# Six-stage decoder on eight cores: the state-space scan laid out as (state, 8 channels), its exponents from 32-row matmuls, and all call orders rewritten

## The chip, the cores and the metric

The program runs on one Trainium2 chip, on all 8 of its cores, each with four of the 32 sequences. The cores share nothing. The time is the device time of the slowest core in microseconds (us).

## The reference, cut to what matters

Six blocks follow each other, each as `x = layernorm(x + f(x))`: rotary linear attention, a 16-head cross attention with an MLP, a mixture of 8 experts (top 2), the state-space layer, one more cross attention, and three 16-leaf trees whose outputs are query, key and value of an attention. Rows are 128 wide and a sequence has 128 steps. The state-space layer is the one that is rewritten:

```python
x_in = x @ w_in                                   # u, 128 channels
dt_low, Bm, Cm = split(x_in @ w_x, [64, 16, 16])  # 16 states
dt = softplus(dt_low @ w_dt + b_dt) * (DT_MAX - DT_MIN) + DT_MIN
A = -exp(A_log)                                   # (128 channels, 16 states)
dA = dt[:, :, None] * A
inp = einsum('bdn,bn,bd->bn', dA, B, u)           # summed over the channels
h = exp(dA) * h + inp[:, None, :]                 # along the 128 steps
y = einsum('bdn,bn->bd', h, C) + Dp * u
```

## The kernel before

**Halves.** A core works on two halves, h = 0 and h = 1, of two sequences each (G = 2, T = G * 128 = 256 columns). Each half goes through all six blocks; half 0 is ahead, half 1 fills its gaps. Each half owns four PSUM banks (`P[h][0..3]`, 128 x 512 f32).

**Order.** Every engine has its own stream of calls such as `ssm_scan(0, 3)`, and the order of the calls is written out by hand for each engine at the end of its block. The engine takes them in exactly that order. A call waits on counting semaphores, so a call that waits holds back everything behind it on its engine.

**State-space layer, per half.** `ssm_in` (L411) makes the step size, u and the rows of B and C from the transposed input. ScalarE and VectorE turn the first into softplus (`ssm_abs`, `ssm_exp`, `ssm_log`, `ssm_relu`, `ssm_softplus`). `ssm_inp` (L418) sums over the channels into 16 rows, which are multiplied with B; then inputs and C are split into three bf16 parts (`split_i`, `split_c`, `ssm_c`), so that bf16 matmuls can copy them exactly. The 128 partitions of the scan are the channels. Eight steps p follow, each with two states side by side in 512 columns: `ssm_decay` (two calls on ScalarE, L1079) writes exp(dt * A) for one state each, with scale and bias per channel; `ssm_state` (L426) spreads the input row and the C row of the two states over the 128 partitions with four matmuls; `ssm_scan` (L841) runs the recurrence on VectorE; `ssm_hc` (L848) multiplies with C out of PSUM. GpSimd adds up six of the eight products (`ssm_acc`, L1197), `ssm_out` (L449) turns and adds this sum and the last two products in PSUM by 24 matmuls with the identity (L462 counts 48 instructions in both halves), and `ssm_sum` (L852) adds the residual.

**What stands around it.** While half 0 is in its scan, VectorE also finishes the first cross attention of half 1, and later its expert sum (`moe_combine`, L789). While half 1 is in its scan, TensorE works on the trees of half 0: per leaf chunk k a `tree_hidden` (L516, f32), a `tree_mask` (L522, bf16) and a `tree_leaves` (L534 or L542, f32), with a relu alternating between ScalarE (L1106) and VectorE (L884). The trees of half 1 and the last attention come after that. `ssm_in(1)` can only start after half 1's expert sum and its layernorm.

**f32 matmuls** appear as two instructions each (a 128x256 one as `x2`), bf16 ones as one.

Of the kernel before, what the change touches and what calls it, by code (L numbers as in the profile page):

```python
# [7 lines left out]
ALU = mybir.AluOpType  # L8
# [21 lines left out]
SUMMED = 6  # L30
HC = 4
# [12 lines left out]
             ("sdp", 1), ("sel_first", 2 * 128), ("fnode", 128), ("fnb", 1), ("fb1", NK)],  # L44
}
PACK_OF = {name: pack for pack, fields in PACKS.items() for name, _ in fields}
BITS = [("sel3", NS * 128), ("leafmask", NK * 128), ("leafmiss", 3 * 128)]
# [12 lines left out]
def decoder(nc, t, out):  # L60
    with ExitStack() as ctx:
# [39 lines left out]
        sbdt, salog, sdp, sel_first = const("sbdt"), const("salog"), const("sdp"), const("sel_first", NS)  # L101
# [3 lines left out]
        sel3 = bits[:, column_of(BITS, "sel3")].bitcast(BF16).rearrange("p (n m) -> p n m", n=NS)  # L105
# [10 lines left out]
        swbc_in = sb("swbc_in", [D, 32 + NS])  # L116
        arate = sb("arate", [D, NS])
        aslope, abase = sb("aslope", [D, NS]), sb("abase", [D, NS])
# [14 lines left out]
        def part(room, at, n=T, rows=128):  # L133
# [23 lines left out]
        uT, za, sp, spu = (part(pt_room, i * T) for i in range(4))  # L157
        yacc = part(pt_room, 4 * T, 2 * T)
        ic = part(pt_room, 6 * T, 2 * T, NS)
        icr = part(attn_room, 0, 2 * T, NS)  # L160
        icm = halves("icm", [NS, 2 * T], BF16)
        ic3 = halves("ic3", [128, 2 * T], BF16)
        bsb = part(attn_room, 2 * T, T, NS)
        four = [scan_room[:, h * 16 * T:(h + 1) * 16 * T] for h in range(HALVES)]
        bara, hs = ([[f[:, (i * 2 + s) * 2 * T:(i * 2 + s + 1) * 2 * T] for s in range(2)] for f in four] for i in range(2))
        hc = [[f[:, (4 + s) * 2 * T:(5 + s) * 2 * T] for s in range(HC)] for f in four]
# [15 lines left out]
        zeros_set, bara_zero, rates_ready, arate_ready, b2_ready, bias_ready = (  # L182
            sem("zeros_set"), sem("bara_zero"), sem("rates_ready"), sem("arate_ready"), sem("b2_ready"), sem("bias_ready"))
# [30 lines left out]
        SP_Z, SP_U, SP_BC = 1, 2, 3  # L214
        TD_BITS, TD_VALUES = 1, 2
# [24 lines left out]
        def _(pe):  # L240
# [170 lines left out]
            def ssm_in(h):  # L411
# [912 lines left out]
```

## Time and profile before

| | |
|---|---|
| median of 3 runs | 195.76 us (195.49 to 196.62) |
| the profiled execution | 195.34 us, span of its slowest core (core 0) 193.8 us |
| spans of the 8 cores | 187.8 to 193.8 us |
| TensorE (PE) busy | 165.7 us (85%), 1054 matmul instructions |
| VectorE (DVE) busy | 118.8 us (61%) |
| ScalarE (ACT) busy | 74.3 us (38%) |
| GpSimd (POOL) busy | 34.4 us (18%) |
| input | 11.79 MB, landed by about 43 us |

The 1.5 us between the span and the device time lie outside the first and the last instruction. PE, DVE, ACT and POOL are the four compute engines; PEld is the weight load of TensorE, which overlaps its matmuls. A line of the timeline merges instructions of one source line that follow each other; its duration reaches to the end of the last one, and the duration of a matmul contains the time in which it drains while the next one already runs. The distance from one start to the next is therefore what a matmul occupies. A granted clock of 1.0 is 2.4 GHz, 0.5 is 1.2 GHz.

### The profile page before, as it was taken

How to read it: one execution, taken by the hardware profiler on the slowest of the kernel's cores; microseconds unless marked ns; L12 is line 12 of the kernel's file. 1: busy time of each engine (PE TensorE's matmuls, PEld its weight loads, DVE VectorE, ACT ScalarE, POOL GpSimd, SP SyncE). 2: the span in 40 equal slices, each digit the busy share in tenths (PEclk: the TensorE clock that was granted, in tenths of full speed). 3: DMA queues.
4: the chain of work that ended last, by engine and by line, in shares of the span. 5: the costliest groups of instructions: out<-in, count | busy, mean ns of one | idle time of the engine just before them, and what ended most of it. 6: DMA issues, size and time to landing. Idle time of an engine off the chain costs nothing.

```text
span 193.8 us, 3728 instructions; the slowest of 8 cores (187.8 to 193.8 us)
## 1 busy us (share of the span) xinstructions
PE 165.7 (85%) x1054; PEld 119.7 (62%) x1054; DVE 118.8 (61%) x301; ACT 74.3 (38%) x187; POOL 34.4 (18%) x42
## 2 busy tenths in 40 slices
PE   6729999999999959857799458998999999999970
PEld 6408866777775633533595343565787877777850
DVE  0077539668767984897856954599864433212344
ACT  0402523534435036775212246667503543132312
POOL 8144370010000002045600102025611000000000
PEclk9995899999999997985559965899999999999997
DMA  4899999920000000000000000000000000000001
GB/s 107 227 315 336 330 323 350 345 112 0 3 0 0 5 0 0 3 0 2 2 0 2 0 5 0 0 0 0 3 0 2 3 2 0 0 3 0 0 3 54
DMA packets 2771, 12.29 MB, mean 63 GB/s; under 512 B 224, under 2 KB 1248, under 8 KB 1984
## 3 DMA queue, kind: packets, MB, share of 16 engines
q1 hardware_dynamic: 2752, 12.05, 19.5%
q8 instruction: 10, 0.16, 0.4%
q14 instruction: 9, 0.07, 0.1%
HBM read 11.79 MB, written 0.26 MB: 62 GB/s over the span
## 4 chain that ended last, share of the span: by engine, by line
PE 62%; DVE 18%; issue 10%; DMA 4%; ACT 2%; DVEq 1%; SPq 1%; POOL 1%; ACTq 0%; POOLq 0%
PE bank L516 10%; PE bank L334 7%; PE bank L534 6%; PE bank L462 4%; DMA pack_attn_mix<-in_attn_mix 4%; PE bank L542 4%; PE bank L378 3%; PE bank L342 3%; DVE experts L841 3%; DVE ln_r L789 3%; PE bank L522 3%; DVE experts L848 2%; PE bank L354 2%; PE bank L259 2%; PE bank L447 2%
## 5 line engine op out<-in xcount | busy, mean ns | idle before, releaser
L516 PE MATMUL bank<-xT,trees 128*128 128x256 f32 x96 | 29.0, 386 | 0.0
L884 DVE TENSOR_SCALAR experts<-bank,pack_scan 128x256 f32<-128x256 f32 x24 | 11.5, 481 | 18.5 <-PE bank L522 18.2
L841 DVE TENSOR_TENSOR_SCAN experts<-experts,bank 128x512 f32<-128x512 f32 x16 | 19.3, 1214 | 2.1 <-PE bank L439 1.8
L1106 ACT ACTIVATE experts<-bank,pack_scan 128x256 f32<-128x256 f32 x24 | 11.3, 473 | 23.6 <-PE bank L522 23.5
L1079 ACT ACTIVATE experts<-pt,abase,aslope 128x254 f32<-128x254 f32 x32 | 17.7, 591 | 6.9 <-DVE experts L841 6.8
L534 PE MATMUL bank<-experts,trees 128*128 128x256 f32 x64 | 19.8, 390 | 0.6 <-DVE experts L884 0.5
L1197 POOL TENSOR_TENSOR pt<-pt,experts 128x512 f32<-128x512 f32 x12 | 15.2, 1269 | 28.1 <-DVE experts L848 28.1
L516 PEld LDWEIGHTS bank<-xT,trees 128*128 128x128 f32 x96 | 17.4, 194 | 2.7 <-issue 0.8
L334 PE MATMUL bank<-kblk,qrow 128*128 128x512 f32 x32 | 16.9, 613 | 0.5 <-DVE qrow L710 0.5
L998 ACT ACTIVATE pt<-bank 128x512 f32<-128x512 f32 x16 | 9.5, 597 | 14.4 <-PE bank L354 7.9
L715 DVE TENSOR_REDUCE mx<-bank 128x4 f32<-128x512 f32 x16 | 10.9, 684 | 4.5 <-PE bank L334 4.4
L522 PE MATMUL bank<-node_bits,pack_bits 128*128 128x256 bf16 x48 | 12.9, 272 | 0.0
L534 PEld LDWEIGHTS bank<-experts,trees 128*128 128x128 f32 x64 | 9.6, 190 | 4.2 <-issue 2.5
L721 DVE TENSOR_TENSOR attn_room<-bank,mx 128x512 f32<-128x512 f32 x16 | 11.0, 689 | 1.7 <-DVE mx L715 0.9
L447 PE MATMUL bank<-ic,pack_bits 128*128 128x256 bf16 x32 | 7.2, 313 | 4.0 <-DVE experts L848 3.9
L848 DVE TENSOR_TENSOR experts<-experts,bank 128x512 f32<-128x512 f32 x16 | 10.6, 666 | 0.1
L342 PE MATMUL bank<-pack_attn_in,attn_room 128*128 128x128 f32 x64 | 9.8, 276 | 0.5 <-DVE attn_room L721 0.4
L342 PEld LDWEIGHTS bank<-pack_attn_in,attn_room 128*128 128x128 f32 x64 | 7.4, 142 | 4.4 <-issue 4.3
L542 PE MATMUL bank<-trees,experts 128*128 128x128 f32 x64 | 10.1, 281 | 0.0
L661 DVE TENSOR_SCALAR x<-ln_r,ln_mv,ln_rs 128x128 f32<-128x128 f32 x20 | 6.0, 346 | 5.6 <-ACT ln_rs L954 5.4
L378 PEld LDWEIGHTS bank<-experts 128*128 128x128 f32 x64 | 8.2, 191 | 1.8 <-issue 1.4
L542 PEld LDWEIGHTS bank<-trees,experts 128*128 128x128 f32 x64 | 8.5, 191 | 1.4 <-issue 0.4
(192 smaller groups left out, 292.4 us busy)
## 6 DMA issues: line engine op xcount, KB each, us to landing
experts<-in_experts SPq DMA_DIRECT2D x2, 2048.0 KB, 19.6
trees<-in_trees SPq DMA_DIRECT2D x1, 3072.0 KB, 33.5
pack_bits<-in_bits SPq DMA_DIRECT2D x1, 1376.0 KB, 25.3
pack_heads<-in_heads SPq DMA_DIRECT2D x1, 643.5 KB, 9.9
pack_attn_mix<-in_attn_mix SPq DMA_DIRECT2D x1, 640.0 KB, 7.7
pack_mlp<-in_mlp SPq DMA_DIRECT2D x1, 521.0 KB, 11.5
pack_scan<-in_scan SPq DMA_DIRECT2D x1, 461.5 KB, 22.6
xin<-in_x SPq DMA_DIRECT2D x2, 128.0 KB, 3.4
```

What stands on the lines that cost most here:

```text
L334: MM(P[h][2 + u % 2][:], cols(qrow[h][:, r, :], b), kblk[h][:, b].rearrange("p j m -> p (j m)"), start=True, stop=True).then_inc(s_ps[h], 1)
L342: m = TR(cols(P[h][1], j), shifted[u % 3][h][:, j, :], ident)
L378: m = MM(cols(P[h][0], e), w_in, w_out, start=(c == 0), stop=(c == HID // 128 - 1))
L516: MM(P[h][k % 2][:, 0:T], fw1[:, f, c, :], xT[h][:], start=True, stop=False)
L522: MM(P[h][k % 2][:, 0:T], leafmask[:, k, :], node_bits[h][:], start=False, stop=True).then_inc(hid_ps[h], 1)
L534: m = MM(bank[:, 0:T], fw2[:, f, c, :], x, start=False, stop=(c == CH - 1))
L542: m = MM(cols(bank, b), cols(x, b), fw2[:, f, c, :], start=False, stop=(c == CH - 1), skip_group_check=True)
L841: V.tensor_tensor_scan(hs[h][p % 2], bara[h][p % 2], P[h][p % 2][:], 0.0, ALU.mult, ALU.add).then_inc(hs_ready[h], 1)
L848: V.tensor_tensor(hc[h][p % HC], hs[h][p % 2], P[h][2 + p % 2][:], ALU.mult).then_inc(hc_ready[h], 1)
L884: V.tensor_scalar(hid[h][k % 4], P[h][k % 2][:, 0:T], fb1[:, k:k + 1], 0.0, ALU.add, ALU.max).then_inc(hid_dve[h], 1)
L1079: A(by_seq(bara[h][p % 2][:, i * T:(i + 1) * T])[:, :, 1:], by_seq(sp[h])[:, :, 1:], ACT.Exp, scale=aslope[:, n:n + 1], bias=abase[:, n:n ...
L1197: Q.tensor_tensor(yacc[h], yacc[h], hc[h][p % HC], ALU.add).then_inc(y_acc[h], 1)
```

## The change

The scan's partitions become (16 states, 8 channels) for one group of 8 channels; 128 channels are 16 such groups, taken two at a time in 512 columns, again in eight units per half. The same B and C then serve every unit.

- Exponents: `ssm_rates` (PE) multiplies 32 rows of dt with a masked matrix `adec` (32 rows x 128 columns), f32, 256 columns, twice per unit; `ssm_decay` then is one exp of 128x508 out of PSUM per unit. The 32 rows are those of strip g = u % 4; both matmuls of a unit use the same strip.
- Input: `ssm_inp` is one f32 matmul with `arep`; `ssm_ic` multiplies it with B and writes the result twice into bank `P[h][2]`, where all eight scans read it. The splits into bf16 parts and the `sel` tables (0.52 MB of `bits`, 0.13 MB of `scan`) are gone, and so is `ssm_state`.
- `ssm_hc` multiplies with C from SBUF, in place. `ssm_acc` on GpSimd is gone.
- Output: `ssm_gather` (PE, 8 f32 matmuls of 128 rows x 32 columns, twice per half) sums over the states; `ssm_y` adds D*u, `ssm_turn` transposes back (2 instructions).
- Buffers: three decay buffers (`RATES`), five state buffers (`STATES`); `ssm_scan(h, 5)` and later wait for `ssm_gather(h, 0)`.
- Constants: `lanes` (DVE), `scan_masks` and `scan_weights` (POOL) build the masks on the chip.
- All call orders are rewritten.

```diff
-            def ssm_state(h, p):  ...
-            def ssm_out(h, n):  ...
+                MM(P[h][1][:, 0:T], arep[:], dtu[h], start=True, stop=True).then_inc(inp_ps[h], 1)
+            def ssm_rates(h, u):
+                two, g = divmod(u, HQ)
+                if u == 0:
+                    pe.wait_ge(scan_consts, SC_ADEC)
+                    pe.wait_ge(dt_ready[h], 1)
+                if u == 1:
+                    pe.wait_ge(bc_sb[h], 1)
+                if u >= 2:
+                    pe.wait_ge(rate_exp[h], u - 1)
+                rows = slice(32 * g, 32 * g + 32)
+                for i in range(2):
+                    m = MM(P[h][(0, 3)[u % 2]][:, i * T:(i + 1) * T], adec[rows, 2 * two + i, :], dt[h][rows, :], start=True, stop=True)
+                m.then_inc(rate_ps[h], 1)
+            def ssm_gather(h, two):
...
+                pe.wait_ge(hc_ready[h], HQ * (two + 1))
                 for i in range(2):
+                    for g in range(HQ):
+                        q = 2 * two + i
+                        m = MM(P[h][1][32 * g:32 * g + 32, 0:T], gather[:, 32 * q:32 * q + 32],
+                               hs[h][(HQ * two + g) % STATES][:, i * T:(i + 1) * T],
+                               start=(q == 0), stop=(q == HQ - 1), skip_group_check=True)
+                m.then_inc(yT_ps[h], 1)
+            def ssm_ic(h):
...
+                V.tensor_tensor(by_seq(P[h][2][:], T), P[h][1][:, 0:T].unsqueeze(1).to_broadcast([128, 2, T]),
+                                bc[h][:, 0:T].unsqueeze(1).to_broadcast([128, 2, T]), ALU.mult).then_inc(ic_ready[h], 1)
+            def ssm_scan(h, u):
+                if u == 0:
                     dve.wait_ge(ic_ready[h], 1)
+                dve.wait_ge(rate_exp[h], u + 1)
+                if u >= STATES:
+                    dve.wait_ge(yT_ps[h], 1)
+                V.tensor_tensor_scan(hs[h][u % STATES], bara[h][u % RATES], P[h][2][:], 0.0, ALU.mult, ALU.add).then_inc(hs_ready[h], 1)
+            def ssm_hc(h, u):
+                dve.wait_ge(hs_ready[h], u + 1)
+                V.tensor_tensor(by_seq(hs[h][u % STATES], T), by_seq(hs[h][u % STATES], T),
+                                bc[h][:, T:2 * T].unsqueeze(1).to_broadcast([128, 2, T]), ALU.mult).then_inc(hc_ready[h], 1)
+            def ssm_decay(h, u):
+                act.wait_ge(rate_ps[h], u + 1)
...
+                if u >= RATES:
+                    act.wait_ge(hs_ready[h], u - RATES + 1)
+                A(by_seq(bara[h][u % RATES])[:, :, 1:], by_seq(P[h][(0, 3)[u % 2]][:])[:, :, 1:], ACT.Exp).then_inc(rate_exp[h], 1)
```

Of the new orders, those that the prediction speaks of: PE (trees of half 0 around the scan of half 1):

```diff
+            moe_experts(1, 3); turn(0, 4); att_scores(0, 0); att_turn(0, 0); turn(1, 3); att_out(0, 0); ssm_in(1)
+            ssm_rates(1, 0); ssm_inp(1); turn(0, 5); ssm_rates(1, 1); tree_nodes(0); tree_hidden(0, 0)
+            ssm_rates(1, 2); tree_hidden(0, 1); tree_mask(0, 0); tree_mask(0, 1); tree_sel(0); ssm_rates(1, 3)
+            ssm_rates(1, 4); ssm_rates(1, 5); tree_leaves(0, 0); tree_hidden(0, 2); tree_mask(0, 2); tree_leaves(0, 1)
...
+            ssm_gather(1, 0); ssm_rates(1, 6); ssm_rates(1, 7); tree_leaves(0, 3); tree_hidden(0, 5); tree_mask(0, 5)
```

DVE (scan of half 0; before, `moe_top(1)` and all behind it stood after `ssm_sum(0)`):

```diff
+            heads_out(1); ssm_scan(0, 3); mlp_relu(1); ssm_hc(0, 2); ssm_scan(0, 4); ssm_hc(0, 3); mlp_sum(1)
+            ln_stats(1, 1); ln_aggr(1); ssm_scan(0, 5); normalize(1, 1); ssm_hc(0, 4); ssm_scan(0, 6); moe_top(1)
+            ssm_scan(0, 7); moe_index(1); ssm_hc(0, 5); moe_index_float(1); ssm_hc(0, 6); moe_one_hot(1)
+            moe_gate_sum(1); ssm_hc(0, 7); moe_both(1); moe_gate_inv(1); moe_gates(1); moe_combine(1, 0); ssm_y(0)
+            moe_combine(1, 1); ssm_sum(0); ln_stats(0, 3); ln_aggr(0); moe_combine(1, 2); moe_combine(1, 3)
```

At the start DVE takes `attn0_bias(1, 0)` and `attn0_bias(1, 1)` ahead of `attn0_rot(0)` (before: behind it). On PE, `turn(0, 2)`, which starts the experts of half 0, stands ahead of `scores(1, 4)`, `scores_turn(1, 2)` and `fold_expert(1, 3)` (before: behind them). In the trees, the order is otherwise as before, with other places for the calls of the other half.

## Rows read from the trace of the kernel before

**Rows 1.** Spans and mean granted TensorE clock of two cores.

```profile
core 0: 193.8 us, clock 0.896
core 3: 187.8 us, clock 0.949
```

**Rows 2.** Busy time by stretch, core 0; (x) counts instructions.

```profile
core 0: us, PE busy (x) PEld busy (x) DVE busy (x) ACT busy (x) POOL busy (x), PEclk, DMA share, GB/s
71.90:114.80 42.90, 32.59 (x188) 21.06 (x187) 32.51 (x87) 19.07 (x47) 9.52 (x9) 0.74 0.00 1
114.80:145.00 30.20, 28.90 (x142) 19.34 (x143) 22.38 (x39) 16.79 (x38) 8.80 (x8) 0.86 0.01 1
145.00:188.40 43.40, 42.19 (x258) 34.06 (x256) 15.35 (x45) 14.69 (x43) 0.73 (x1) 1.00 0.01 2
```

**Rows 3.** Timeline of PE, core 0: both `ssm_in` and the last attention.

```profile
71.90 1.06 PE L414 MATMUL bank<-xT,swz 128*128 128x256 f32 x2
...
114.79 1.19 PE L414 MATMUL bank<-xT,swz 128*128 128x256 f32 x2 [0.73 <-ACT xT L943]
...
187.66 0.68 PE L493 MATMUL bank<-rden,attn_room 128*128 128x128 f32 x4 [0.68 <-DVE rden L888]
```

**Rows 4.** The same three places on core 3.

```profile
72.06 0.60 PE L414 MATMUL bank<-xT,swz 128*128 128x256 f32 x2
...
110.71 1.19 PE L414 MATMUL bank<-xT,swz 128*128 128x256 f32 x2 [0.73 <-ACT xT L943]
...
181.63 0.68 PE L493 MATMUL bank<-rden,attn_room 128*128 128x128 f32 x4 [0.68 <-DVE rden L888]
```

**Rows 5.** Timeline of DVE, core 0: scan of half 0 and what follows.

```profile
79.61 0.41 DVE L827 TENSOR_TENSOR attn_room<-pt,ic 16x256 f32<-16x256 f32 x1
...
80.83 1.22 DVE L841 TENSOR_TENSOR_SCAN experts<-experts,bank 128x512 f32<-128x512 f32 x1
...
83.13 2.33 DVE L841 TENSOR_TENSOR_SCAN experts<-experts,bank 128x512 f32<-128x512 f32 x2
...
102.82 0.42 DVE L852 TENSOR_TENSOR ln_r<-bank,x 128x256 f32<-128x256 f32 x1 [3.23 <-PE bank L462]
...
106.97 2.67 DVE L789 SCALAR_TENSOR_TENSOR ln_r<-bank,gates,ln_r 128x128 f32<-128x128 f32 x10
```

**Rows 6.** Timeline of DVE, core 3: first scan and `ssm_sum`.

```profile
79.46 1.22 DVE L841 TENSOR_TENSOR_SCAN experts<-experts,bank 128x512 f32<-128x512 f32 x1
...
98.74 0.42 DVE L852 TENSOR_TENSOR ln_r<-bank,x 128x256 f32<-128x256 f32 x1 [1.51 <-PE bank L462]
```

**Rows 7.** Costliest groups of instructions (busy, mean ns, idle before).

```profile
L848 DVE TENSOR_TENSOR experts<-experts,bank 128x512 f32<-128x512 f32 x16 | 10.6, 666 | 0.1
...
L998 ACT ACTIVATE pt<-bank 128x512 f32<-128x512 f32 x16 | 9.5, 597 | 14.4 <-PE bank L354 7.9
```

**Rows 8.** Timeline of PE, core 0: a 16-row pair among other matmuls.

```profile
123.67 0.49 PE L506 MATMUL bank<-node_bits,pack_bits 128*128 128x256 bf16 x3
124.09 1.13 PE L437 MATMUL bank<-pt,pack_scan 16*128 16x256 f32 x4
125.15 0.39 PE L447 MATMUL bank<-ic,pack_bits 128*128 128x256 bf16 x2
```

**Rows 9.** Timeline of PE, core 0: one chunk of the trees.

```profile
163.40 0.59 PE L516 MATMUL bank<-xT,trees 128*128 128x256 f32 x2
163.84 0.27 PE L522 MATMUL bank<-node_bits,pack_bits 128*128 128x256 bf16 x1
163.94 0.60 PE L534 MATMUL bank<-experts,trees 128*128 128x256 f32 x2
```

**Rows 10.** Timeline of PE, core 0: matmuls of 32 columns.

```profile
80.04 1.08 PE L354 MATMUL bank<-pt,vz 128*32 128x128 f32 x32
```

**Rows 11.** Chain that ended last, core 0: the output matmuls of half 1.

```profile
141.53 2.93 PE bank L462 x24
```

**Rows 12.** Timeline of DVE, core 0: `attn0_sin(0)`, beside GpSimd's product.

```profile
11.56 1.83 DVE L676 TENSOR_TENSOR attn_room<-attn_room,pack_attn_mix 128x256 f32<-128x256 f32 x2
```

More of the change, by code:

```diff
@@ new lines, in _ @@
+            ctx_hv(0); attn0_out(0); ctx_ak(0); attn0_kv(1); ctx_av(0); ctx_mk(0); attn0_mix(1); ctx_hk(1); ctx_hv(1)
+            attn0_out(1); turn(0, 1); fold_expert(0, 0); heads_q(0); fold_expert(0, 1); scores(0, 0); scores(0, 1)
+            ctx_ak(1); ctx_av(1); scores_turn(0, 0); scores(0, 2); fold_expert(0, 2); scores_turn(0, 1); scores(0, 3)
+            fold_expert(0, 3); scores_turn(0, 2); scores(0, 4); ctx_mk(1); scores_turn(0, 3); scores(0, 5)
+            scores_turn(0, 4); values(0, 0); scores(0, 6); scores_turn(0, 5); scores(0, 7); turn(1, 1)
@@ new lines, in _ @@
+            turn(0, 3); scores_turn(1, 5); ssm_in(0); scores(1, 7); scores_turn(1, 6); ssm_rates(0, 0); ssm_inp(0)
+            ssm_rates(0, 1); scores_turn(1, 7); ssm_rates(0, 2); values(1, 1); ssm_rates(0, 3); ssm_rates(0, 4)
+            mlp_in(1); ssm_rates(0, 5); ssm_rates(0, 6); mlp_out(1); ssm_gather(0, 0); ssm_rates(0, 7); turn(1, 2)
+            moe_logits(1); moe_experts(1, 0); moe_experts(1, 1); moe_experts(1, 2); ssm_gather(0, 1); ssm_turn(0)
+            moe_experts(1, 3); turn(0, 4); att_scores(0, 0); att_turn(0, 0); turn(1, 3); att_out(0, 0); ssm_in(1)
@@ L920, in _ @@
[L920 to L924 removed]
+            warm_zero(); attn0_bias(0, 0); attn0_bias(0, 1); attn0_bias(1, 0); attn0_sin(0); attn0_bias(1, 1)
@@ new lines, in _ @@
+            ln_stats(1, 2); ln_aggr(1); normalize(1, 2); att_inv(0, 0); att_sum(0, 0); ssm_relu(1); ssm_base(1)
+            ln_stats(0, 4); ssm_dt(1); ln_aggr(0); ssm_dtu(1); normalize(0, 4); ssm_ic(1); ssm_scan(1, 0)
+            tree_bits(0); ssm_scan(1, 1); ssm_hc(1, 0); ssm_scan(1, 2); ssm_hc(1, 1); ssm_scan(1, 3); tree_relu(0, 1)
+            ssm_hc(1, 2); ssm_scan(1, 4); ssm_hc(1, 3); tree_relu(0, 3); ssm_scan(1, 5); ssm_hc(1, 4); ssm_scan(1, 6)
+            tree_relu(0, 5); ssm_scan(1, 7); ssm_hc(1, 5); ssm_hc(1, 6); ssm_hc(1, 7); tree_relu(0, 7); ssm_y(1)
@@ L1156, in zero_starts @@
                 for h in range(HALVES):
-                    for s in range(2):
+                    for s in range(RATES):
                         i = Q.memset(by_seq(bara[h][s])[:, :, 0:1], 0.0)
```

405 lines of the change are left out of this document (150 added, 255 removed).

## The prediction

> **What bounds the kernel now.** I read the cores first, then the busy time by stretch, then the timelines at three marks: `ssm_in(0)`, `ssm_in(1)`, and the last attention matmul. The cores differ by 6.0 us [rows 1], and the marks say where. On core 0 they lie at 71.90, 114.79 and 187.66 [rows 3], on core 3 at 72.06, 110.71 and 181.63 [rows 4]. So both cores need 72 us for the first part; the middle takes 42.9 against 38.65, the last 72.9 against 70.9. The rest, from the last matmul to the end, is 6.1 us on either core, and 1.5 us lie outside the span. Core 0's TensorE had a granted clock of 0.74 in the middle and 0.86 behind it [rows 2], a mix of its two levels, 1.2 and 2.4 GHz: the slowest core is the one with more time at 1.2 GHz.
>
> In the middle stretch DVE sets the pace: 32.5 us busy of 42.9 on core 0, with PE at the same sum but inflated by its clock [rows 2]. Between the first scan and `ssm_sum(0)` core 0 takes 21.99 us [rows 5] and core 3 19.28 [rows 6]; from there to `ssm_in(1)` both take 11.97 [rows 3 to 6]. In the last stretch PE is the bound: 28.9 of 30.2 and 42.2 of 43.4 us busy [rows 2]. There each microsecond of TensorE work that is added or removed moves the end by as much. So the change must be priced twice: by DVE in half 0, by PE in half 1.
>
> **Prices.** At 2.4 GHz an f32 matmul of 256 columns occupies 0.44 us and a bf16 one 0.10 to 0.11 (starts 163.40, 163.84, 163.94) [rows 9]. A scan follows the one before it after 2.33 - 1.21 = 1.12 us [rows 5]; a product lasts 0.67 [rows 7], 0.60 from start to start with the same overlap of about 0.07.
>
> No row shows an f32 matmul of 32 rows. The nearest are the two of 16 rows, L437: the three bf16 matmuls before them occupy 0.32 from 123.67, so the array is free at 123.99, and the next full matmul starts at 125.15 [rows 8]. That is 1.16 us for 2 x 0.43: fewer rows save nothing, and going in and out of such a pair costs 0.30. I take this for a unit of `ssm_rates`: 1.16 alone, 0.86 behind another unit. The bounds are 0.43 (two units on different strips side by side) and 1.16 always.
>
> `ssm_gather` is like L354: 32 instructions of 128 columns lasted 1.08 us, drain included [rows 10], where one after another they would need 32 x 0.107 = 3.4. Four strips of columns run at once. A gather has 16 instructions of 256 columns: 16 x 0.215 / 4 = 0.86, with 0.3 for in and out 1.16.
>
> **First part (to `ssm_in(0)`): -0.5.** Two biases of half 1 stand ahead of `attn0_rot(0)`, about 1 us of DVE, of which part hides behind GpSimd's product, which slows `attn0_sin` to 0.92 per instruction anyway [rows 12]. Late by 0 to 0.9, I take 0.4. Later `turn(0, 2)` passes `scores(1, 4)` (two passes of 512 columns, 0.86), four transposes (0.43) and `fold_expert(1, 3)` (0.86): 2.1 us of PE. But DVE must do the same shifts before `ssm_relu(0)`, so only its idle slots can be won; I take 0.9 of 0 to 2.1. Building the masks adds two DVE calls of 0.1 to 0.3, and on POOL it puts `attn0_res(1)` and `ctx_blocks(1)` behind a wait for `lanes`. `ctx_blocks(1)` is first needed by `scores(1, 0)`, seven score units later; without that cover it would cost some 2 us. The smaller DMAs were hidden: the last input lands near 43 us and is used after 119. 0 us.
>
> **Middle (`ssm_in(0)` to `ssm_in(1)`): -5.2 on the slowest core.** (a) To the first scan: 8.9 us on core 0 (71.90 to 80.83), 7.4 on core 3. The splitting of the input, some seven DVE calls of 0.3 to 0.4 (L827) [rows 5], goes; one product of 0.67 (`ssm_ic`) comes, and PE goes into its row strip once. I take 7.3. (b) From the first scan to `ssm_sum`: 8 x 1.12 + 8 x 0.60 = 13.8 us. The first attention's end for half 1 stays in between; core 3's 19.28 less 13.8 and less the 1.51 of its last wait [rows 6] leaves 4.0 for it, splits and small waits, of which I keep 3.0. Pulled ahead into this part are the router of half 1 (from `ssm_sum` at 102.82 to the first combine at 106.45, 3.6 us, less about 1.5 for the layernorm of half 0: 2.1) and four combine instructions of 0.26 [rows 5]: 1.05. `ssm_y` is 0.4. Sum 20.4. New waits: scan 3 behind `values(1, 1)` and the rates that follow it, scan 5 behind `ssm_gather(0, 0)`, 0 to 2.5 together; I take 1.2. So 21.6. (c) From `ssm_sum` to `ssm_in(1)`: 11.97 - 2.1 - 1.05 = 8.8. Together 37.7, against 42.9 on core 0 (-5.2) and 38.65 on core 3 (-1.0). The gain is thus for the larger part the return of what the 1.2 GHz stretch took; it needs a TensorE that is busier there. Its units of 1.16 fit into DVE's 1.72 per unit.
>
> ScalarE goes from 16 calls to 8 of about 0.60 [rows 7], and GpSimd loses its six sums: both stood beside DVE, so 0 us by themselves. Each decay is now one call later than its matmuls, and three buffers let it run two units ahead.
>
> **Last part (`ssm_in(1)` to the end): +3.9 on PE, -0.2 in the tail.** Away: B and C 0.43, `ssm_inp` 0.86, the 16-row pair 1.16, 30 bf16 matmuls 3.2, and 24 instructions of L462, 24 x 0.107 = 2.6 [rows 11]: 8.3 us. New: B and C 0.86, `ssm_inp` 0.43, 16 x 0.43 = 6.9 for the rates, 0.3 for each of the five groups in which they stand (0; 1; 2; 3 to 5; 6 and 7) 1.5, two gathers 2.3, the turn 0.2: 12.2 us. The difference is 3.9, bounds 1.3 (the back-to-back units side by side, three of 0.86 saved) and 4.8 (each unit alone). The scan of half 1 itself isn't waited for while tree chunks are there to fill, so the earlier first scan wins nothing. In the tail `att_sum(0, 1)` passes `tree_values(1)` and one layernorm piece: 0.2.
>
> **Sum.** -0.5 - 5.2 + 3.9 - 0.2 = -2.0 against the profiled 195.34, so 193.3 us. That execution lies 0.42 below the median of 195.76, inside what the runs scatter; I leave it at 193.3.
>
> **The rivals.**
>
> *Row strips side by side (0.19).* `ssm_rates(1, 3)`, `(1, 4)`, `(1, 5)` and `(1, 6)`, `(1, 7)` stand behind each other on different strips of rows. Column strips do overlap here [rows 10]; the 16-row pair used one strip twice and didn't [rows 8]. Against it: each unit waits until the exp of the one two before has emptied its bank. If they overlap, 3 x 0.86 = 2.6 us go: 190.7. The Trainium skill, "TensorE: Matmul & The Clock Gate", Part 3 (row/col tiling), says that matmuls on different 32-row strips run concurrently, 3.07 times as fast for four; by that rule this would be the outcome wherever the waits let two units be issued together.
>
> *Middle and last part cancel (0.18).* If the kernel's slowest core before was the only one to gain, and another with much 1.2 GHz time takes its place, the middle gives 3, not 5.2. Core 3 bounds this: with -1.0 there it would end at 187.8 + 1.5 - 0.5 - 1.0 + 3.9 - 0.2 = 191.5, and a core that takes the clock losses seen on core 0 (4.25 in the middle, 2.0 behind) is at most 197.8. Two thirds of them on top of 191.5 is 195.7.
>
> *TensorE paces the scan of half 0 (0.19), the other side.* At 1.2 GHz a unit costs 2 x 0.86 and about 0.4, so 2.1 us against DVE's 1.72: from there on DVE waits 0.4 a unit, and for gathers of 1.7 as well. Core 0 was at the low level for much of this stretch, 0.74 on average [rows 2]. For it: the new units still leave PE idle between them. Against: at 2.4 GHz PE is needed for 1.16 + 0.3 for its other work in each 1.72, more than before. If the low level stays for the eight units, 8 x 0.4 + 2 x 0.9 = 5.0 us of the middle's gain are lost: 198.3; if it stays for most of them, some 197. It decides from 3.4 us lost on, where the time passes 196.7.
>
> *The forecast (0.44)*: 191.8 to 194.8.
>
> **Range and chances.** A run of this kernel can be told from no change at about 0.5%, 1.0 us. The first case and the first rival are faster than that, 0.63; the cancelling case is the same, 0.18; the last is slower, 0.19. The range must reach from the first rival's 190.7, less a little, to most of the last: 190.0 to 197.6.
>
> **What the new profile would show.** First scan about 7.3 us behind `ssm_in(0)`, `ssm_in(1)` 36 to 39 us behind it on the slowest core: the middle is right. DVE idle ahead of scans, released by ScalarE after a late `ssm_rates`, with a clock of 0.5: the last rival. Two units of `ssm_rates` starting within less than 0.86 us: the first. From `ssm_in(1)` to the last attention matmul 3.9 us more than 70.9 to 72.9: the last part is right; if it is no longer, PE's work isn't the bound I take it for. Scans of more than 1.22 us or products over 0.70 would make all of it wrong, as would a turn of half 0's second layernorm later than now.

## The result: slower, where faster was forecast

The changed kernel takes 200.46 us (median of 10 runs) beside 196.08 for the kernel before, a ratio of 1.019 with a 95% interval of 1.014 to 1.025. The forecast was 193.3 in a range of 190.0 to 197.6, so the time lies outside the range and on the other side of no change. Medians here count all runs; the ratios, here and below, leave out those in which some cores ran disturbed at a lower clock. The profiled execution took 199.93 us.

The cores first, as in [rows 1] (span, mean granted clock), three of the eight:

```profile
core 0: 194.4 us, clock 0.902
...
core 3: 185.9 us, clock 0.949
...
core 7: 197.9 us, clock 0.868
```

The cores differed by 6.0 us between cores 0 and 3 before; now it is 12.0 us. Core 3 is even faster than it was (185.9 against 187.8). Cores 1 and 4 end at 190.0 and 189.0 us, cores 2, 5 and 6 at 197.7, 195.1 and 194.6. Whatever made the kernel slower strikes five cores and leaves three alone, and the clock follows it.

Next the three marks of [rows 3, 4], on the slowest core, 7, in its timeline of PE (start, duration, instruction). `ssm_in` is L410 now and the last attention matmul L483:

```profile
73.73 0.60 PE L410 MATMUL bank<-xT,swz 128*128 128x256 f32 x2
110.37 1.15 PE L410 MATMUL bank<-xT,swz 128*128 128x256 f32 x2
191.88 0.68 PE L483 MATMUL bank<-rden,attn_room 128*128 128x128 f32 x4 [0.68 <-DVE rden L868]
```

and on core 3:

```profile
69.63 0.60 PE L410 MATMUL bank<-xT,swz 128*128 128x256 f32 x2
107.81 1.15 PE L410 MATMUL bank<-xT,swz 128*128 128x256 f32 x2
179.83 0.68 PE L483 MATMUL bank<-rden,attn_room 128*128 128x128 f32 x4 [0.68 <-DVE rden L868]
```

The middle takes 36.6 us on core 7 and 38.2 on core 3. The last part takes 72.0 on core 3 and 81.5 on core 7. The same three marks read on all eight cores give this table (it is worked out from such rows, not a view):

| core | `ssm_in(0)` | middle | last part |
|---|---|---|---|
| before, 0 | 71.9 | 42.9 | 72.9 |
| before, all | 71.3 to 73.7 | 38.6 to 42.9 | 70.9 to 72.9 |
| after, 1, 3, 4 | 75.9, 69.6, 73.9 | 36.2, 38.2, 37.2 | 71.9, 72.0, 71.9 |
| after, 0, 2, 5, 6 | 71.6, 75.8, 71.7, 71.8 | 37.2, 36.5, 38.0, 37.2 | 79.6, 79.4, 79.3, 79.6 |
| after, 7 | 73.7 | 36.6 | 81.5 |

The last part has two lengths, 72 and 79.5 us, and an outlier of 81.5. The busy times of the 30 us behind `ssm_in(1)`, core 7 first and then core 3, tell what differs (the columns are those of [rows 2]):

```profile
core 7: us, PE busy (x) PEld busy (x) DVE busy (x) ACT busy (x) POOL busy (x), PEclk, DMA share, GB/s
110.40:140.00 29.60, 28.19 (x93) 17.35 (x92) 16.04 (x28) 9.36 (x21) 0.00 (x0) 0.57 0.00 1
```

```profile
107.80:138.00 30.20, 27.86 (x151) 19.11 (x150) 23.21 (x44) 11.77 (x28) 0.00 (x0) 0.93 0.01 1
```

There core 7's TensorE is as busy as core 3's (28.2 and 27.9 us) and gets 93 instructions through where core 3 gets 151. Its clock is 0.57 against 0.93. There is no added wait in it: in the timeline of core 0, PE, the clock comes back to 2.4 GHz at 112.0 us, and falls again at 115.4, in the middle of work. The second `ssm_rates` of half 1 is the one that begins at 114.67, and the third runs at the low level:

```profile
112.75 1.10 PE L434 MATMUL bank<-pt,adec 32*128 32x256 f32 x4 [0.44 <-DVE pt L799]
...
114.67 1.36 PE L434 MATMUL bank<-pt,adec 32*128 32x256 f32 x4
...
117.97 2.07 PE L434 MATMUL bank<-pt,adec 32*128 32x256 f32 x4
```

From 112.75 to 117.97 there isn't one gap, in the lines left out neither. The granted clock of these stretches on core 0:

```profile
102.00:112.00 10.00, 7.41 (x24) 5.87 (x24) 4.79 (x19) 3.71 (x13) 0.52 (x1) 0.50 0.01 2
112.00:115.40 3.40, 2.96 (x13) 1.90 (x12) 2.31 (x7) 2.03 (x6) 0.00 (x0) 1.00 0.00 0
115.40:132.50 17.10, 16.22 (x44) 9.98 (x43) 9.61 (x12) 4.52 (x9) 0.00 (x0) 0.50 0.00 0
```

and those behind `ssm_in(1)` on core 0 of the kernel before:

```profile
114.79:123.00 8.21, 7.58 (x17) 3.38 (x17) 2.90 (x9) 4.79 (x13) 1.18 (x2) 0.50 0.01 2
123.00:187.66 64.66, 62.83 (x378) 49.53 (x379) 34.19 (x72) 26.69 (x68) 8.35 (x7) 1.00 0.00 1
```

The third line of the changed kernel is the finding: 17.1 us at 1.2 GHz with PE busy for 16.2 of them. Cores 2, 5 and 6 show the same 17 us; on core 7 the clock doesn't come back between the two stretches at all (104.9 to 135.6). Cores 1, 3 and 4 have no second stretch, though they run the same instructions in the same order; what spares them stays open. The kernel before had its low stretch behind `ssm_in(1)` too, up to 123.0 us, but from there to the last attention the clock never fell again, on any core.

DVE, core 7, first scan and `ssm_sum(0)`, which answer to [rows 5, 6]:

```profile
79.65 2.33 DVE L819 TENSOR_TENSOR_SCAN experts<-experts,bank 128x512 f32<-128x512 f32 x2 [0.17 <-DVE bank L810]
...
100.40 0.42 DVE L832 TENSOR_TENSOR ln_r<-bank,x 128x256 f32<-128x256 f32 x1
```

From `ssm_in(0)` to the first scan 5.9 us, to `ssm_sum` 20.75, to `ssm_in(1)` 9.97. The likely theory for the long stretch is: 32-row matmuls in the stretch where the clock has to come back keep or pull it down (theory A). The rival is that the clock falls because of waits, or because of 32-row work anywhere.

### The profile page after: what moved, and what is told of

Its sections match the earlier page's. It is cut to its first block, busy times and chain, and to the rows that moved or that the text cites. A ratio compares the mean times of both kernels' runs of the same rounds, so it can differ in the third digit from the quotient of the medians.

```text
span 197.9 us, 3628 instructions; the slowest of 8 cores (185.9 to 197.9 us)
## 1 busy us (share of the span) xinstructions
PE 172.3 (87%) x1070; PEld 122.4 (62%) x1070; DVE 114.4 (58%) x291; ACT 63.3 (32%) x163; POOL 17.4 (9%) x30
## 4 chain that ended last, share of the span: by engine, by line
PE 68%; DVE 16%; issue 9%; ACT 4%; DVEq 1%; ACTq 0%
PE bank L506 11%; PE bank L434 8%; PE bank L524 8%; PE bank L330 5%; PE bank L532 4%; PE bank L338 3%; PE bank L512 3%; PE bank L374 3%; DVE experts L819 2%; PE bank L244 2%; PE bank L350 2%; PE bank L255 2%; PE bank L262 2%; DVE ln_r L784 2%; DVE experts L823 1%
## 5 line engine op out<-in xcount | busy, mean ns | idle before, releaser
L506 PE MATMUL bank<-xT,trees 128*128 128x256 f32 x96 | 30.6, 402 | 0.0
L524 PE MATMUL bank<-experts,trees 128*128 128x256 f32 x64 | 20.9, 410 | 0.6 <-ACT experts L1072 0.6
L506 PEld LDWEIGHTS bank<-xT,trees 128*128 128x128 f32 x96 | 18.3, 203 | 3.0 <-issue 0.7
L434 PE MATMUL bank<-pt,adec 32*128 32x256 f32 x64 | 19.0, 499 | 1.1 <-ACT experts L1046 0.9
L434 PEld LDWEIGHTS bank<-pt,adec 32*128 32x128 f32 x64 | 11.2, 235 | 7.4 <-issue 5.9
L1046 ACT ACTIVATE experts<-bank 128x508 f32<-128x508 f32 x16 | 9.4, 593 | 15.4 <-PE bank L434 15.4
L524 PEld LDWEIGHTS bank<-experts,trees 128*128 128x128 f32 x64 | 10.4, 203 | 4.7 <-issue 3.4
L930 ACT ACTIVATE ln_rs<-ln_mv,eps 128x2 f32<-128x2 f32 x12 | 3.5, 294 | 22.9 <-DVE ln_mv L647 22.7
L823 DVE TENSOR_TENSOR experts<-experts,pt 128x512 f32<-128x512 f32 x16 | 10.6, 675 | 0.0
L403 PE MATMUL bank<-moe,xT 128*128 128x512 f32 x16 | 9.3, 713 | 0.0
```

Source lines behind the costliest of these rows:

```text
L434: m = MM(P[h][(0, 3)[u % 2]][:, i * T:(i + 1) * T], adec[rows, 2 * two + i, :], dt[h][rows, :], start=True, stop=True)
L506: MM(P[h][k % 2][:, 0:T], fw1[:, f, c, :], xT[h][:], start=True, stop=False)
L524: m = MM(bank[:, 0:T], fw2[:, f, c, :], x, start=False, stop=(c == CH - 1))
L823: V.tensor_tensor(by_seq(hs[h][u % STATES], T), by_seq(hs[h][u % STATES], T), bc[h][:, T:2 * T].unsqueeze(1).to_broadcast([128, 2, T]), AL ...
```

## The experiments

The first four ran on one chip and share the runs of the kernel before (195.04 us). All are told in the order in which they ran.

**1. All of `ssm_rates` on 128 rows.** The same columns are computed, with weights from a table `afull` that is `adec` in 32 rows and zero in the other 96. GpSimd builds it with a memset and four copies.

```
-  m = MM(P[h][(0, 3)[u % 2]][...], adec[rows, 2 * two + i, :], dt[h][rows, :], ...)
+  m = MM(P[h][(0, 3)[u % 2]][...], afull[:, g, 2 * two + i, :], dt[h], ...)
```

> The changed kernel, with every ssm_rates matmul over all 128 rows: its weights are the same 32-row strip of adec, laid out once by GpSimd into a table that is zero in the other 96 rows. Same results, same number and width of matmuls. Theory A (matmuls of 32 rows let TensorE's granted clock fall and keep it at 1.2 GHz while they are mixed in): the second stretch at 1.2 GHz behind ssm_in(1), about 17 us long on five cores of the changed kernel, is gone; the last part takes 72 to 75 us instead of 79 to 82, and the time is 192 to 195 us. Theory B (the clock falls from TensorE's idle time, the waits on ScalarE's exps and the DVE-bound stage ahead of it): the stretch stays, and the time is 200 us or, since no two units can then run side by side (3 x 0.86 us), 202. Theory C (the time is TensorE's added work, whatever the clock): 200 to 203.

Measured: 192.91 us, ratio 0.991 (0.987 to 0.994), as theory A had it. No core has a second low stretch, and the last part is 71.3 to 71.4 us on all eight, even less than the 72 to 75 expected. The busy times of core 0 in the first 30 us of it:

```profile
109.27:139.00 29.73, 28.55 (x151) 21.09 (x151) 23.14 (x44) 12.04 (x28) 0.00 (x0) 0.95 0.01 1
```

151 instructions in 29.7 us at a clock of 0.95, against core 7's 93 at 0.57. One edit that adds no speed to any instruction brings the ratio from 1.019 to 0.991, some 5.6 us (the two medians, not taken side by side, differ by 7.5), and turns slower into faster.

It also answers the rival of the waits. On core 0 the clock comes back at 112.5 us here, and the first unit of half 1 follows behind a wait of 0.45, much as in the changed kernel (112.0, then 0.44 ahead of 112.75). This time the clock stays up:

```profile
113.24 1.10 PE L436 MATMUL bank<-pt,afull 128*128 128x256 f32 x4 [0.45 <-DVE pt L801]
```

**2. 128 rows in half 1 alone.** The edit of run 1 under `if h == 1`.

> As the kernel with full rows, but only for half 1; half 0 keeps its 32-row matmuls. Theory A: the loss sits in the last part, where the trees of half 0 need TensorE, so nearly all of the gain of full rows is there, 192 to 196 us; the middle keeps 36 to 38 us. Theory B and C: 200 us or more.

Measured: 194.11 us, ratio 0.997 (0.993 to 1.001). The last part is 71.1 to 71.7 on all cores, so the loss there is gone. The middle is 38.2 to 39.9 us, above the 36 to 38 expected, against 36.6 to 38.2 in run 1; in the mean of the cores 39.2 against 37.7. On cores 0, 1, 2 and 6, where it is 39.9, 6.9 us around 94 to 101 are at 1.2 GHz, where run 1's core 0 has 3.4. But cores 3 and 4 have the same 6.9 us with a middle of 38.2, and the changed kernel, with 32 rows in half 0 too but without the table `afull`, has a mean middle of 37.2. So what half 0's 32-row units cost there is not shown; 1.5 us is the difference between these two runs only.

**3 and 4. The converse: 32-row or 128-row matmuls added to the kernel before.** One more pair in each of the eight steps of half 1's `ssm_state`; its result is overwritten.

```
+  if h == 1:
+      rows = slice(32 * (p % 4), 32 * (p % 4) + 32)      # run 4: slice(0, 128)
+      for i in range(2):
+          MM(P[h][p % 2][:, i * T:(i + 1) * T], ident[rows, :], uT[h][rows, :], ...)
```

> The converse, on the kernel before: in half 1 each of the eight ssm_state calls first issues two f32 matmuls of 32 rows (strip p % 4) by 256 columns into the bank that its own matmuls then overwrite. Work added: 16 x 0.43 us plus 0.15 to 0.3 us for each of 8 excursions into 32-row mode, 8 to 9 us, less the waits in it. Theory A: the clock stays at 1.2 GHz behind ssm_in(1) for longer than the 3 to 8 us it does before, on most cores until the eighth call, and the time is 5 or more us above that with 128 rows, 208 to 214. Theories B and C: no difference beyond the 1 to 2 us of the excursions, 203 to 205.

> The same additions to the kernel before, with 128 rows: 16 x 0.43 = 6.9 us on TensorE where it is the bound, 202 to 204 us by every theory; the clock behind ssm_in(1) as in the kernel before or better.

Measured: 202.34 us with 32 rows (median of four, from 200.92), and 199.81 to 210.69 in five runs with 128 rows, too unsteady for a ratio. The two profiled executions took 201.28 and 201.79, each below what any theory had expected. The loss of clock did not appear: in both, the clock rises as in the kernel before and stays. Theory A in its wide form (32-row work lets the clock fall, wherever) missed here. What these two runs do give is a price. Core 3 with 32 rows and core 6 with 128 have the same clock in their last part, 0.98:

```profile
111.37:189.38 78.01, 76.25 (x427) 57.51 (x427) 37.44 (x81) 31.33 (x81) 9.50 (x9) 0.98 0.00 1
```

```profile
113.98:189.81 75.83, 74.07 (x426) 58.35 (x427) 37.42 (x81) 31.32 (x81) 9.52 (x9) 0.98 0.01 1
```

The kernel before needs 70.9 at that clock [rows 4]. Sixteen 128-row matmuls cost 4.9 us, 0.31 each where a pure 0.43 was the price in the forecast (where the rest went wasn't traced); in 32 rows they cost 7.1. The difference over eight pairs is 0.27 us a pair, close to the 0.30 that the forecast took for going in and out.

**5. A probe of the clock alone.** Blocks of float32 matmuls of 256 columns, back to back, nothing else: 50 instructions of each kind (60 of the mix), 70 of 128 rows between the blocks.

```
for k in range(50): MM(P[4][:, 0:256], w[s0, 0:128], x[s0, 0:256], ...)            # one strip of 32 rows
for k in range(50): ... w[32 * (k // 2 % 4):..., 0:128] ...                        # four strips in turn
for k in range(50): MM(P[2][:, 0:256], wz[:, 0:128], x[:, 0:256], ...)             # 96 of 128 rows zero
for k in range(60): rows = s0 if k % 4 < 2 else full; MM(...)                      # two and two by turns
for k in range(50): MM(P[3][:, 0:256], w[0:64, 0:128], x[0:64, 0:256], ...)        # 64 rows
```

> A probe that leaves the whole decoder out: TensorE alone issues f32 matmuls of 256 columns without a wait, in eleven blocks: 70 of 128 rows, 50 of one 32-row strip, 70 of 128 rows, 50 that change strip after every second one (over four strips and four banks), 70 of 128 rows, 50 of 128 rows of which 96 hold weights of zero, 70 of 128 rows, 60 alternating two of 32 rows and two of 128, 70 of 128 rows, 50 of 64 rows, 70 of 128 rows. Output is not computed. Theory A (32-row matmuls count too little for the clock): granted clock 1.0 in the blocks of 128 rows, falling to 0.5 inside the block of one 32-row strip (50 x 0.43 = 21 us at 2.4 GHz, up to 43 us at 1.2), and at 1.0 in the block with zero weights; the alternating block tells whether half of them is enough to hold it. Theory B (only idle time counts): 1.0 throughout, 21.5 us for each block of 50. The block that changes strips takes 21.5 us if strips run one after another and about 11 if two units run side by side.

Its timeline of PE on core 0 (each instruction is two recorded passes, so the count is double), then the clock of the first blocks:

```profile
38.87 37.91 PE L48 MATMUL bank<-x,w 32*128 32x256 f32 x100
...
109.57 6.31 PE L52 MATMUL bank<-x,w 32*128 32x256 f32 x100
...
146.12 21.75 PE L56 MATMUL bank<-x,wz 128*128 128x256 f32 x100
...
198.02 31.82 PE L61 MATMUL bank<-x,w 32*128 32x256 f32 x120
...
259.98 21.85 PE L65 MATMUL bank<-x,w 64*128 64x256 f32 x100
```

```profile
38.87:43.70 4.83, 4.83 (x23) 4.17 (x23) 0.00 (x0) 0.00 (x0) 1.00 0.00 0
43.70:76.70 33.00, 33.00 (x79) 25.26 (x77) 0.00 (x0) 0.00 (x0) 0.51 0.00 0
...
81.20:109.50 28.30, 28.30 (x131) 24.66 (x129) 0.00 (x0) 0.00 (x0) 0.99 0.00 1
```

A TensorE that is busy for 33.00 of 33.00 us with 32-row matmuls of one strip fell to 1.2 GHz and stayed there until 128-row work came. With 96 of 128 rows zero it kept 2.4 GHz, at 21.75 us for 100 passes: what counts is that the instruction addresses the rows, not what their weights are. 64 rows, and a half and half mix, held the clock up as well. Four strips in turn needed 6.31 us for 100 passes, 3.4 times as fast as 128-row passes and less than the 11 us expected of two units side by side. The blocks that kept the clock were short, 32 us of the mix and 22 of 64 rows, and none of them had a wait in it.

**6 and 7. Which units matter.** 128 rows in half 1's first three units only (`if h == 1 and u < 3`), and in its last five only (`u >= 3`).

> The changed kernel with ssm_rates on all 128 rows (padded weights) only for half 1's first three units; the other thirteen units keep 32 rows. Theory A (32-row matmuls in the stretch in which the clock has to come back, right behind ssm_in(1), hold it at 1.2 GHz for 17 us or more): the long low stretch of the last part is gone on all cores and the last part is 71.5 to 73 us; time 193.5 to 196. Theory B (any 32-row units in half 1, also later ones, let the clock fall): low stretches stay on some cores, only elsewhere (from about scan 10 on), and the time is 197 to 200.

> The opposite part: half 1's units 3 to 7 on all 128 rows, its first three and all of half 0 on 32 rows. Theory A: the low stretch behind ssm_in(1) stays on several cores, ends sooner than in the changed kernel (10 to 17 us, none of 31), time 197 to 200. Theory B: shortened to nothing or almost, time 193.5 to 196, as for the first three.

Measured: 194.88 us with the first three, 200.88 with the last five (ratios 1.003, 0.992 to 1.014, and 1.019, 1.013 to 1.025). The kernel before scattered from 193.13 to 203.6 on this chip, with its median at 196.57; these two ratios rest on two of its runs, 193.13 and 195.49. With the first three the last part is 71.3 to 71.7 us on seven cores and 72.8 on core 4, which has one low stretch of 3.4 us. With the last five it is 76.2 to 78.2 on seven cores, with low stretches of 10 us on four of them and of 24 on three, more than the 10 to 17 expected. Core 0 in that run, from `ssm_in(1)`:

```profile
114.43:132.80 18.37, 18.10 (x43) 11.75 (x43) 9.40 (x20) 6.31 (x15) 0.00 (x0) 0.50 0.00 0
```

Against core 3 with the first three:

```profile
114.85:130.00 15.15, 13.19 (x62) 9.89 (x62) 12.42 (x24) 7.95 (x18) 0.00 (x0) 0.94 0.00 1
```

So three units of two matmuls each decide whether 10 to 24 us run at 1.2 GHz. Theory A holds in its narrow form.

**8. 128 rows and DVE's order at the start as before.** In the changed kernel `attn0_bias(1, 0)` stands ahead of `attn0_sin(0)`. On core 2 it has to wait for TensorE, and `attn0_rot` with the matmul behind it waits too. DVE, then PE, of the changed kernel, core 2:

```profile
14.70 0.56 DVE L663 TENSOR_TENSOR attn_room<-bank,pack_attn_mix 128x384 f32<-128x384 f32 x1 [2.11 <-PE bank L262]
```

```profile
17.29 1.19 PE L267 MATMUL bank<-attn_room 128*128 128x128 f32 x4 [1.41 <-DVE attn_room L677]
```

Core 3, whose clock is 1.00 there where core 2's is 0.50, has that matmul at 14.37. (So early the clock's column alone can mislead: core 4 shows 1.00 from 7 to 26 us, and yet this group of matmuls lasts 1.19 us there as on core 2, where core 3 needs 0.68.) The edit, on top of run 1:

```
-  attn0_bias(0, 1); attn0_bias(1, 0); attn0_sin(0); attn0_bias(1, 1); attn0_rot(0); attn0_mask(0)
+  attn0_bias(0, 1); attn0_sin(0); attn0_rot(0); attn0_bias(1, 0); attn0_bias(1, 1); attn0_mask(0)
```

> ssm_rates on all 128 rows in both halves, and VectorE's order at the start as in the kernel before (the two biases of half 1 behind attn0_rot(0)). If the late kv(0) (17.3 us instead of 14.4 where the clock is low at the start) is what made ssm_in(0) late on the slowest cores (77.3 against 71.1 us), kv(0) starts at about 14.4 on all cores and the time is 190.5 to 192. If not, ssm_in(0) stays late on the same share of cores and the time is 192.5 to 193.5, that of the full rows alone.

Measured: 192.42 us, ratio 0.981 (0.977 to 0.984). The matmul starts at 14.2 to 16.1 us, not at 14.4 on all cores, in the mean of the cores 15.25 against 16.04 in run 1. But `ssm_in(0)` begins at 72.4 to 76.2, no sooner than in run 1 (71.1 to 77.3; means 74.6 and 74.4). The spread at the end shrank (slowest core 190.3 against 192.2), and the ratio went down by 0.010 while the times differ by 0.5 us. Against the two runs of the kernel before on which the ratios of runs 6 and 7 rest, it would be 0.990, no better than run 1's 0.991. So a gain by this edit isn't shown.

**9. The same order in the changed kernel, 32 rows kept.**

> The changed kernel with its 32-row units, and only VectorE's order at the start as in the kernel before. Prices the start term by itself: kv(0) at about 14.4 us on all cores and a time 0.5 to 2 us below the changed kernel's 200.5, 198.5 to 200, if the start costs as the traces show (2.9 us on the cores where the clock is low there, hidden in part later); the long low stretch in the last part stays on several cores. If the start costs nothing on the slowest core: 200 to 201.

Measured: 199.00 us, ratio 1.013 (1.009 to 1.017), 1.5 us under the changed kernel's 200.46. The intervals of the two ratios overlap, and against those same two runs this one would be 1.024, so a gain isn't shown here either. The matmul comes at 14.2 to 16.0 us, mean 15.1 against 16.0. The long low stretch is there as before: the last part is 77.9 to 79.6 us on six cores and 71.9 on two.

**10. A second probe: can a mix bring the clock back?** Each block of 90 instructions begins after some 14 us without TensorE work.

> A probe that computes nothing of the reference: float32 matmuls of 256 columns in blocks, 70 of 128 rows first, then four blocks of 90 instructions each of which begins after a pause of about 10 us in which TensorE is idle and its clock falls: 128 rows only; two of one 32-row strip and two of 128 rows by turns; 64 rows only; four of 32 rows and two of 128 by turns; a last block of 70 of 128 rows. Theory A (32-row work does not bring the clock back): the clock rises a few us into the block of 128 rows, later or not at all in the mixed blocks, latest where four of six are 32-row ones. Rival (once the clock can be held by a mix, as in the first probe, it also rises with it): the mixed blocks show the same few us at 1.2 GHz as the block of 128 rows.

The busy times of core 0: the 128-row block in two pieces, the two-and-two mix, the 64-row block, the four-to-two mix, and the last block of 128 rows in two pieces:

```profile
52.28:57.60 5.32, 5.32 (x13) 4.24 (x14) 0.00 (x0) 0.00 (x0) 0.50 0.00 0
57.60:94.00 36.40, 36.38 (x169) 31.68 (x167) 0.00 (x0) 0.00 (x0) 1.00 0.00 0
...
107.94:198.10 90.16, 90.16 (x180) 52.57 (x180) 0.00 (x0) 0.00 (x0) 0.50 0.00 0
212.10:289.20 77.10, 77.10 (x180) 59.74 (x180) 0.00 (x0) 0.00 (x0) 0.50 0.00 0
303.20:388.90 85.70, 85.70 (x180) 54.98 (x180) 0.00 (x0) 0.00 (x0) 0.50 0.00 0
402.90:405.70 2.80, 2.80 (x7) 2.26 (x8) 0.00 (x0) 0.00 (x0) 0.50 0.00 0
405.70:438.00 32.30, 29.04 (x135) 25.23 (x133) 0.76 (x2) 0.00 (x0) 1.00 0.03 9
```

In the first probe the half and half mix and the 64 rows held a high clock; here, begun from a low one, the same two ran 90 and 77 us without a gap and without the clock rising. 128-row work raised it both times, 5.3 and 2.8 us into its block, and on the other seven cores too the clock was low from before the mixed block until the last. Work that can hold the clock need not be able to raise it. That fits the long stretches, in which the clock is down while 32-row units stand among 128-row work.

It doesn't explain how the clock falls in the first place. On cores 0, 2, 5 and 6 of the changed kernel it had come back, and it fell again after a wait and one or two 32-row units; no block of the probes has both, and the mix without waits in run 5 didn't fall. That the units are needed for the fall is shown by runs 1 and 6, how they bring it about is open. Open is also why run 3 was spared. On its core 0 the first added pair comes at 121.17, 4.1 us behind the return of the clock at 117.1, against 0.75 in the changed kernel; whether that distance is the reason wasn't tried.

**11. 32 rows again where the clock is up.** Run 8 with 32 rows in half 1's units 3 to 7 (128 rows only `if h == 0 or u < 3`).

> The version that was fastest so far (all of ssm_rates on 128 rows, VectorE's order at the start as in the kernel before, 192.4 us at a ratio of 0.981) with 32 rows again in half 1's units 3 to 7, where the clock is up. If 32-row units do no harm once the clock is at 2.4 GHz and pairs of them run side by side, the last part is as long or up to 1 us shorter and the ratio is 0.976 to 0.984, with no second low stretch. If they do harm there too, low stretches of 10 us or more appear behind scan 10 and the ratio is 0.99 or more.

Measured: 193.33 us, ratio 0.995 (0.991 to 0.998). Neither case came quite true: the last part is 72.8 us on all eight cores, 1.5 more than with 128 rows, and each has one low stretch of 3.4 us, right behind the first 32-row units. On core 0 that is

```profile
123.90:127.30 3.40, 3.40 (x11) 2.25 (x10) 3.39 (x5) 0.59 (x3) 0.00 (x0) 0.50 0.00 0
```

The clock had been up since 113.6, so a clock that is up doesn't protect by itself; but this fall lasts 3.4 us and not 17. The side-by-side units save less than that costs.

**12. A cheaper table.** In all kernels with `afull` so far, `ssm_in(0)` stood later than in the changed kernel (mean 74.0 to 75.2 against 73.0). GpSimd in run 8, core 2:

```profile
59.92 1.80 POOL L1129 MEMSET afull<- 128x2048 f32 x1
61.86 2.82 POOL L1133 COPY afull<-adec 32x512 f32<-32x512 f32 x4
64.95 0.64 POOL L1168 TENSOR_TENSOR x<-x,pack_mlp 128x256 f32<-128x256 f32 x1 [0.27 <-POOL afull L1133]
```

The last line is `heads_res(1)`, which half 1's layernorm behind it needs; it stood at 61.04 in the changed kernel. Run 12 puts the memset at the start, `heads_res(1)` ahead of the table, and builds the table by four products:

```
+  Q.memset(afull[:], 0.0)                      # behind b2parts, at the start
-  ctx_blocks(1); scan_weights(); heads_res(1)
+  ctx_blocks(1); heads_res(1); scan_weights()
```

> The fastest version so far (all of ssm_rates on 128 rows, VectorE's order at the start as before) with the padded table built by four products straight from its sources instead of one product, a memset and four copies; its memset stands in GpSimd's idle time at the start and heads_res(1) stands ahead of it on GpSimd. In the kernels with the padded table ssm_in(0) begins at 74.0 to 74.6 us in the mean of the cores, against 73.0 in the changed kernel, and GpSimd's table work (58.7 to 64.7 us) stands ahead of heads_res(1). If that is the reason, ssm_in(0) comes at about 73 us in the mean and the time is 1 to 1.5 us lower: 191 to 191.5, ratio 0.973 to 0.977. If the later ssm_in(0) is only the time at the low clock at the start, which differs from core to core, nothing changes: 192 to 192.5, ratio 0.98.

Measured: 190.44 us (189.96 to 190.73), ratio 0.979 (0.973 to 0.984) beside 195.52. `ssm_in(0)` has its mean at 73.0 us again, the middle is 36.7 to 36.8 and the last part 71.3 on every core; `heads_res(1)` starts at 45.66 on core 2. The earlier memset, the order and the four products weren't tried apart. In time it is 2.0 us under run 8, more than expected; by the ratios the two can't be told apart, as the kernel before was 1.05 us faster beside run 12. It is the version with the lowest time, about 2% under the kernel before and 10 us under the changed one.

## Why the prediction was wrong, by its own steps

**First part: -0.5, measured +1.8 on the slowest core.** `ssm_in(0)` came at 73.73 us on core 7, against 71.90. On core 3 it came at 69.63 against 72.06, 2.4 us sooner, but there TensorE was at 1.2 GHz from 15.0 to 21.9 us before and isn't now, so this doesn't price the reordering, for which 0.9 was taken. The start was taken at +0.4 within 0 to 0.9; runs 8 and 9 put it at 0.8 to 0.9 in the mean of the cores, the upper bound. The forecast read the order on a core whose biases were never late and did not ask what happens where TensorE feeds them at 1.2 GHz. In the mean of the cores nothing of it is left at `ssm_in(0)` (72.9 us in run 9, 73.0 in the changed kernel), so whether run 9's 1.5 us are more than scatter is open. Which cores get the low clock in the first 25 us differs from run to run, and its cause wasn't tried.

**Middle: -5.2, measured -6.3.** 36.6 us on the slowest core, 37.2 on core 0, where 37.7 was forecast. The step to the first scan was shorter (5.9 for 7.3), `ssm_sum` sooner (20.75 for 21.6), the rest longer (10.0 for 8.8). The reading that DVE sets the pace there held (30.3 us busy of 36.6), and so did the return of part of the lost clock (0.88, where core 0 had 0.74 before). The scan took 1.216 us and the product 0.675, as priced.

**Last part: +3.9, measured +1.1 at an equal clock and +8.6 on the slowest core.** This is the step that failed, in its assumption and not only in its size. As a sum of instructions it was too high. Core 3, with [rows 4] at nearly the same clock, needs 72.0 for 70.9. Units on different strips do run side by side, as on core 3:

```profile
118.20 1.14 PE L434 MATMUL bank<-pt,adec 32*128 32x256 f32 x8
120.21 1.10 PE L434 MATMUL bank<-pt,adec 32*128 32x256 f32 x4 [0.88 <-ACT experts L1046]
121.24 0.28 PE L523 MATMUL bank<-selT,b2parts 128*128 128x256 bf16 x1
...
124.38 1.07 PE L446 MATMUL bank<-experts,gather 128*32 128x256 f32 x16
125.38 1.14 PE L434 MATMUL bank<-pt,adec 32*128 32x256 f32 x8
126.45 0.70 PE L524 MATMUL bank<-experts,trees 128*128 128x256 f32 x2
```

Two units (x8) last 1.14, one (x4) 1.03 from start to start. The pair from 118.20 is followed by a wait of 0.88 for ScalarE's exp; the one at 125.38 by none. That makes six groups, where the forecast had five; they need 6.6 us from start to start, 7.4 with that wait, where 8.4 were taken, and each of the two gathers 1.00 where 1.16 was. That leaves some 1.5 us of the gap of 2.8 unexplained by single terms: PE's idle time, the low clock at the head and what the tree matmuls hide.

The rest, 7.5 us on four cores and 9.5 on core 7, came from a term that was not in the sum: the price of each unit was 0.43 a matmul at 2.4 GHz, and nothing asked what these units do to the clock itself. The same work shows it. From `ssm_in(1)` to the third pair of tree matmuls of L506 takes core 3 13.99 us (107.81 to 121.80), core 7 21.73 (110.37 to 132.10):

```profile
126.12 2.08 PE L434 MATMUL bank<-pt,adec 32*128 32x256 f32 x8
...
132.10 1.06 PE L506 MATMUL bank<-xT,trees 128*128 128x256 f32 x2
```

The three parts on the slowest cores add up, 1.8 - 6.3 + 8.6 = 4.1 us, to what the span grew by (193.8 to 197.9). With 1.1 us in the last part they would have left the kernel faster than before. Runs 1, 6 and 7 show the missing term by removing all or part of it. Run 10 shows by itself how a low clock stays low under mixed work; how it falls from 2.4 GHz among the first units stays open.

**The rivals.** *Row strips side by side* had its mechanism right, and not its time: a pair side by side saves under 1 us, and the clock took 7.5. The Trainium skill, "TensorE: Matmul & The Clock Gate", Part 3, says that four strips ran 3.07 times as fast; the probe's 3.4 agrees in kind. *Middle and last part cancel* did not happen: the middle gained on all cores, though only 0.5 us on core 3, whose granted clock in it was 0.83 after 0.91 before. *TensorE paces the scan of half 0* came closest, in that it put the danger into the low clock and on the slower side, but it had the wrong half. DVE was kept waiting for ScalarE's exp for 4.2 us over the sixteen scans of both halves, and the middle was shorter than forecast, not 5.0 us longer. It asked what 1.2 GHz does to a 32-row unit (2.1 us estimated, 2.0 measured), and not what 32-row units do to the clock.

The rest from the last matmul to the end was 6.0 us as before. The 0.2 in the tail can't be seen apart.

## What to carry over

Price a narrow matmul twice, by its time and by what it does to the clock: 32 of 128 rows save no time unless strips run side by side, and right behind a stretch at 1.2 GHz they can hold TensorE at that level, or bring it back there, for 17 us or more, where rows filled up with zeros cost nothing more in the pass and let the clock come back. Where cores of one run differ in clock, read each term on a slow and on a fast core before the sum is made. A table that GpSimd builds is free only if nothing that is waited for stands behind it in its queue, which run 12 bears out without proving it.

## What was not expected of the hardware

TensorE without a gap, 33 us of 33 busy, at 1.2 GHz (run 5). The Trainium skill, "TensorE: Matmul & The Clock Gate", Part 1, says that the gate goes by how busy TensorE has been lately; the clock of 0.50 at the start of each block behind run 10's pauses agrees, but by these probes being busy isn't enough, and the measurement decides: with a single 32-row strip it falls, and with 64 rows or half of the instructions on 32 rows it neither fell from 2.4 GHz (run 5) nor rose from 1.2 (run 10, 77 and 90 us).

GpSimd's work can slow DVE's: the two layernorm instructions of `x` (L658) took 1.92 us beside GpSimd's memset and product in run 8, and 0.60 later in the same run, core 2:

```profile
59.95 1.92 DVE L658 TENSOR_SCALAR x<-ln_r,ln_mv,ln_rs 128x128 f32<-128x128 f32 x2
...
74.28 0.60 DVE L658 TENSOR_SCALAR x<-ln_r,ln_mv,ln_rs 128x128 f32<-128x128 f32 x2 [0.35 <-ACT ln_rs L936]
```

It doesn't slow all of it: right behind, beside GpSimd's copies, the DVE instruction that reads PSUM (L712) took 0.67 us, where the same instruction has a mean of 0.685 in the changed kernel.
